# Two weight loads for the fourth layer move ahead of the second layer's output weights in SyncE's DMA queue

**Profile.** How to read it: one execution, slowest core, us unless ns; L and a number is a source line. 1 busy time by engine, 2 the same in 40 slices (tenths; PEclk the granted TensorE clock), 3 DMA queues, 4 the chain that set the end, 5 groups by cost and what they waited for, 6 DMA issues and landing times.

```text
span 294.4 us, 4520 instructions; the slowest of 8 cores (285.6 to 294.4 us)
## 1 busy us (share of the span) xinstructions
PE 261.5 (89%) x1698; PEld 206.1 (70%) x1698; DVE 171.1 (58%) x434; ACT 149.3 (51%) x266; POOL 62.4 (21%) x83
## 2 busy tenths in 40 slices
PE   6999999879988899806999999998886999899996
PEld 6777676448988755705999899995465884574655
DVE  4160568994766657062367798669895325933411
ACT  1334457866347466602576798795544322442521
POOL 2060356540220105006002101122042001320000
PEclk9999999999999999965599999999999999999999
DMA  7999999586003099970002000440660000000001
GB/s 147 302 317 344 342 284 194 176 270 224 3 0 145 16 302 227 325 274 0 2 0 72 24 1 2 144 141 3 220 263 1 2 0 0 0 2 0 0 1 36
DMA packets 7063, 35.38 MB, mean 120 GB/s; under 512 B 1313, under 2 KB 2593, under 8 KB 4674
## 3 DMA queue, kind: packets, MB, share of 16 engines
q1 hardware_dynamic: 7042, 35.10, 38.4%
HBM read 34.84 MB, written 0.26 MB: 119 GB/s over the span
## 4 chain that ended last, share of the span: by engine, by line
PE 64%; DVE 12%; DMA 8%; ACT 6%; issue 5%; POOL 3%; SPq 1%; DVEq 0%; ACTq 0%; POOLq 0%
PE ps_out L817 12%; DMA arena_c<-in_f_d 8%; PE ps_out L632 6%; PE ps_piece L584 5%; PE ps_piece L558 4%; PE ps_piece L642 3%; PE ps_score L1014 3%; PE ps_out L1033 3%; PE ps_extra L651 2%; PE ps_extra L1014 2%; POOL arena_d L411 2%; PE ps_score L970 2%; PE ps_extra L970 2%; PE ps_piece L517 2%; PE ps_score L679 1%
## 5 line engine op out<-in xcount | busy, mean ns | idle before, releaser
L396 POOL TENSOR_TENSOR rstd<-var_eps,neghalf 128x1 f32<-128x1 f32 x20 | 11.5, 576 | 90.3 <-DVE var_eps L1401 88.4
L411 POOL TENSOR_TENSOR arena_d<-arena_d 96x512 f32<-96x512 f32 x16 | 20.2, 1269 | 31.6 <-DVE arena_d L1547 30.8
L402 POOL TENSOR_TENSOR attn_at<-attn_at,srec 128x512 f32<-128x512 f32 (+1 forms) x16 | 15.6, 988 | 30.5 <-DVE srec L1438 30.5
L1545 DVE TENSOR_TENSOR arena_d<-ps_extra,arena_d 96x512 f32<-96x512 f32 x16 | 10.9, 680 | 16.1 <-PE ps_extra L651 15.7
L1075 ACT ACTIVATE xnT<-ps_piece 128x256 f32<-128x256 f32 x16 | 6.0, 381 | 27.9 <-PE ps_piece L498 27.7
L1149 ACT ACTIVATE arena_a<-arena_a,first,lut_step 128x512 f32<-128x512 uint8 (+1 forms) x27 | 19.5, 773 | 0.0
L1075 ACT ACTIVATE arena_d<-ps_piece 128x512 f32<-128x512 f32 (+1 forms) x20 | 10.1, 504 | 17.5 <-PE ps_piece L642 8.4
L498 PE MATMUL ps_piece<-ident,xn 128*128 128x128 f32 x32 | 6.8, 295 | 12.3 <-DVEq L1413 10.5
L1149 ACT ACTIVATE values_at<-arena_a,first,lut_step 128x512 f32<-128x512 uint8 (+1 forms) x24 | 17.3, 757 | 0.1
L1139 ACT ACTIVATE attn_at<-attn_at 128x512 f32<-128x512 f32 (+2 forms) x20 | 10.8, 542 | 12.2 <-DVE attn_at L1431 12.2
L642 PE MATMUL ps_piece<-xnT,arena_a 128*128 128x256 f32 x64 | 15.7, 387 | 1.1 <-ACT c L1075 0.7
(11 more groups left out here) (263 smaller groups left out, 619.5 us busy)
## 6 DMA issues: line engine op xcount, KB each, us to landing
arena_b<-in_a_kcq SPq DMA_DIRECT2D x2, 2304.0 KB, 27.1
arena_b<-in_a_wq SPq DMA_DIRECT2D x4, 1024.0 KB, 11.5
arena_b<-in_a_wo SPq DMA_DIRECT2D x4, 1024.0 KB, 5.5
arena_a<-in_a_q SPq DMA_DIRECT2D x8, 448.0 KB, 14.5
arena_b<-in_f_gu SPq DMA_DIRECT2D x1, 2304.0 KB, 8.6
arena_a<-in_f_idx SPq DMA_DIRECT2D x1, 2144.0 KB, 10.1
arena_b<-in_a_wo SPq DMA_DIRECT2D x1, 2048.0 KB, 23.5
arena_c<-in_f_d SPq DMA_DIRECT2D x2, 1024.0 KB, 23.3
```

Of the source, the lines that this page charges most:

```text
L402: pool.tensor_tensor(a3, a3, srec[:, i, since:until].unsqueeze(2).broadcast_to([P, until - since, L]), ALU.mult)\
L411: pool.tensor_tensor(rot[:, h % ROTS], prod_cos[:, h % 2], prod_sin[:, h % 2], ALU.add).then_inc(rotated, 1)
```

**Starting point.**

| what | before |
|---|---|
| median of 3 runs | 296.74 us (295.88 to 296.84) |
| the profiled execution, its own time | 296.15 us |
| its span on the slowest core (core 4) | 294.4 us |
| spans of the cores, 0 to 7 | 294.2, 286.1, 289.9, 290.4, 294.4, 285.6, 288.2, 290.2 us |
| mean granted TensorE clock, cores 0 to 7 | 0.965, 0.988, 0.971, 0.976, 0.965, 0.988, 0.982, 0.982 |
| TensorE matmul busy | 261.5 us (89%) |
| VectorE, ScalarE, GpSimd busy | 171.1, 149.3, 62.4 us |
| bytes over DMA | 35.38 MB |

**Computes.**

```python
def xattn(x, kv_c, Wq, w_kc_q, w_kc_kv, W_qr, W_kr, Wo):      # layers 0, 1, 3
    q_hk = (x @ Wq.T).reshape(b, s, H, K)                     # H 16, K 128
    q_big = einsum('bshk,hkq->bshq', q_hk, w_kc_q)            # q 192
    kv_r = kv_c * cos + rotate_half(kv_c) * sin               # 64 rows of context
    q_r = einsum('bshq,hqr->bhsr', q_big, W_qr)
    k_r = einsum('bld,hdr->bhlr', kv_r, W_kr)
    attn = softmax(einsum('bhsr,bhlr->bhsl', q_r, k_r))
    ctx_lat = einsum('bhsd,hkd->bshk', einsum('bhsl,bld->bhsd', attn, kv_r), w_kc_kv)
    return ctx_lat.reshape(b, s, H * K) @ Wo.T

for n in range(4):
    x = x + tanh(g_xattn[n]) * xattn_n(layernorm(x), ...)
    x = x + tanh(g_ffn[n]) * ffn_n(layernorm(x), ...)
# ffn_0: ternary weights; ffn_1: four "thought" steps through d1 (256x1024) and
# d2 (1024x256), broadcast and gated; ffn_2: weights from a table of 16; ffn_3: experts
```

**Modification.** In SyncE's program the loads of `qk3` and `kcq3`, each with its own wait, now stand ahead of the two halves of `wo1`, where they stood behind them. No wait, size, buffer or other engine's program changes.

```diff
         for g in range(HALVES):
             sp.wait_ge(slot_used, 1 + g)
             load_half("wq", 1, g)
-        for g in range(HALVES):
-            sp.wait_ge(slot_used, 3 + g)
-            load_half("wo", 1, g)
         sp.wait_ge(qk_used, 1)
         load("qk3", wb["qk"], a["a3_qk"])
         sp.wait_ge(kcq_used, 1)
         load("kcq3", wb["kcq"], a["a3_kcq"])
+        for g in range(HALVES):
+            sp.wait_ge(slot_used, 3 + g)
+            load_half("wo", 1, g)
         sp.wait_ge(outs, 2 * TB)
         load("f1d", f1["d1"], a["f1_d1"])
         load("f1d", f1["d2"], a["f1_d2"])
```

**Effect.** Run time went down by 5.3%.

| what | before | changed |
|---|---|---|
| median | 296.31 us of 4 runs (295.80 to 296.84) | 280.56 us of 4 runs (280.36 to 280.78) |
| ratio | | 0.9468, 95% interval 0.9445 to 0.9491 |
| profiled execution, its own time | 296.15 us | 280.48 us |
| span of the slowest core | 294.4 us | 278.7 us |
| spans of the cores | 285.6 to 294.4 us | 277.7 to 278.7 us |

The kernel is 15.8 us faster, and the eight cores, which had been up to 8.8 us apart, now end within 1.0 us.

The account below looks back on a forecast made before the run. Bound by arrival of thought weights d1 and d2: without 10.3 us of wait and 6.5 us of low clock, the slowest core goes from 294.4 to about 277.6 us; plus 2.3 us to the median, 280.0 us, range 276.5 to 285.5 us.

Parts of the forecast that it names:

- The wait goes: 10.3 us: VectorE's whole wait for d2 ahead of its sum, before the second layer's residual addition, should go: 10.3 us.
- d2 lands near 114 us, from 235 GB/s: SyncE's queue moved 6,144 KB from 100.3 to 127.2 us; without 3,072 KB, d2 lands near 114 us, VectorE ready at 116.89.
- The clock stays up: 6.5 us: TensorE behind its transpose goes on almost without a pause, so 14.89 us at clock 0.56 lose 6.5 us more.
- Cores 1 and 5 lose less and come to the same 278 us: Cores 1 and 5, at 286.1 and 285.6 us with shorter wait and dip, come to about 278 us.
- 2.3 us between the span of the slowest core and the median: Added to the slowest core's forecast span of about 277.6 us to give the median, 280 us.
- The output weights behind the expansion weights still arrive in time: Second layer's output weights, needed at 99.56 us: first half arrives near 96 us at 235 GB/s, so no cost.
- The way to the other side: Slow moved loads hold output weights past 117 us; TensorE stands over 17 us in second layer's fold: about 300 us; slower 0.03.

Follow-up runs that it names:

- the last run: Changed kernel with the same 3,072 KB of rank and expansion weights loaded again ahead of d1: 292.14 to 296.13 us, ratio 0.9977 to the kernel before.
- the last two runs: Changed kernel again, no edit: 280.73 us, ratio 0.9505; and changed kernel with the moved 3,072 KB loaded twice: ratio 0.9977; both to the kernel before.

**Why the prediction was right, and which terms were off.**

The main cause of the 15.8 us is the place of d1 and d2, the thought weights, in SyncE's DMA queue. On core 4, the slowest before, whose span fell by 16.0 us, 10.2 us are a wait that is gone and 5.8 us are TensorE's clock, which no longer falls behind that wait. Before, 3,072 KB of weights that the fourth layer needs much later were issued just ahead of them, d2 landed 123 to 127 us into the span, and VectorE waited 6.4 to 10.3 us for it in front of the second layer's residual addition. With those 3,072 KB issued earlier, that wait is zero on all cores. With them loaded early and then a second time ahead of d1, the wait was 10.03 us again and the time was that of the kernel before (ratio 0.9977, 0.9857 to 1.0098). With nothing moved early but d1 and d2 put in front, most of the gain was there (ratio 0.958, 0.9461 to 0.9699). So the empty stretch of the queue was a place to put the bytes, and no gain was seen from it by itself, but for the 1.65 us that the slowest core waited for the expansion weights when these came last.

- *The wait goes: 10.3 us.* Right. On core 4 TensorE's transpose, which hangs on the addition, moved from 134.64 to 124.41 us, 10.2 us.
- *d2 lands near 114 us, from 235 GB/s.* Right within 1 us: on core 7 it landed near 115 us, and VectorE was ready at 117.2 us. The margin was 2 us, not the 3 us that the forecast had.
- *The clock stays up: 6.5 us.* The mechanism was right, the term a little too large: it measured 5.8 us (from the transpose to the end, 159.8 us before and 154.0 us now, core 4). The forecast took 14.89 us of busy time times (1 - 0.56), as if all of that busy time would shrink with the clock. With TensorE kept busy through the pause and VectorE's wait left in place, that stretch was 153.7 to 155.2 us on all cores: the term is the clock's. That its size came out so near has some luck in it: on five of the eight cores the same term was 1.2 to 1.9 us, on two of them behind pauses of 10.30 and 10.43 us, and it is the slowest core that has 5.8 us.
- *Cores 1 and 5 lose less and come to the same 278 us.* Right: from 286.1 and 285.6 to 278.2 and 278.3 us.
- *2.3 us between the span of the slowest core and the median.* A little too large. The forecast took it from the median of 296.74 us and the span of 294.4 us, which are not of one execution. The execution with that span took 296.15 us, 1.8 us more, and now it is 280.48 us against 278.7 us, again 1.8 us. The 0.5 us too much made up in part for a span that was forecast at 277.6 us and measured 278.7 us, so that 280.0 us against 280.56 us is nearer than the terms are.
- *The output weights behind the expansion weights still arrive in time.* Right in its outcome, mis-sized in its term. The expansion weights were to end near 91 us and the first half of the output weights near 96 us; by the trace of core 7 they landed 14.0 us behind an issue at 80.91 us, near 95 us, and 9.1 us behind 88.32 us, near 97.4 us. TensorE wants them at 99.94 us, so 2.5 us were left, not 3.5 us. 2,304 KB in 14.0 us are 169 GB/s, not the 235 GB/s that the forecast took from another stretch.
- *The way to the other side,* TensorE held by late output weights until past 117 us, did not come: the first half was there 2.5 us before it was wanted.

The Trainium skill, page "DMA: Bandwidth & Descriptors", section "Queues, rings and completion order", says that each DMA engine consumes a queue's descriptors in ring order. The traces agree: the landing of d2 followed the bytes ahead of it, 123 to 127 us with the 3,072 KB, near 115 us without.

Of the clock, the traces show that behind the pause of 10.47 us TensorE was granted 0.56 over 15.4 us, for the most part the lower of its two levels, 1.2 and 2.4 GHz, and that with products of ones in the pause core 4 ran at 1.00 over the same stretch while VectorE still waited 6.8 us for d2, and core 5 at 1.00 from 125 to 152 us with a wait of 9.96 us. The Trainium skill, page "TensorE: Matmul & The Clock Gate", section "What's actually happening", says that the low level is the default state and that activity releases it; the trace agrees, with these numbers.

What I did not foresee in the experiments was how the slowest of eight cores hides a term. With TensorE kept busy I expected 6 to 6.5 us and measured 1.9 us at a ratio of 0.9937 (0.9873 to 1.0001). The core with the latest d2 sets the time: VectorE waited 11.2 us there, the filler ended 2.46 us too soon, and its transpose started at 138.09 us. The term is seen in the cores' stretches behind the transpose, at most 155.2 us instead of 159.8 us, and not clearly in the median.

**What to carry to other kernels.**

In a queue that is served in order, look for bytes that nobody needs soon standing ahead of bytes that an engine is about to wait for, and price them by the rate of that very stretch: here 3,072 KB cost 10.2 us of waiting. Count what the pause does to TensorE's clock as a term of its own (5.8 us here), and expect that it can remain whole on the slowest core when the pause is merely shortened, as it did here when 768 KB alone were moved and the longest pause was 6.7 us instead of 10.5 us. Moving the waiting instruction behind the urgent ones helps only if nothing behind it is urgent as well: here that gained 1.4%, where on the same chip putting d1 and d2 first in the queue gained 4.2%, and the change itself 5.3%, or 5.0% when it was measured once more beside the last run.

**What the runs showed of the hardware that I had not expected.**

The cost of the low clock did not go by the length of the pause. In the kernel before, a pause of 6.70 us (core 2) left a stretch behind it of 159.3 us and one of 10.43 us (core 7) a stretch of 155.6 us, against 154.0 to 154.3 us with no pause. With the fourth layer's rank weights alone (768 KB) moved ahead, pauses of 5.87 and 6.07 us left 159.7 and 155.8 us. Above 154.0 us, each core came out at 1.2 to 2.0 us or at 5.3 to 5.8 us, in both kernels. The traces show that the two kinds differ in how long the clock stayed low. Two cores of the kernel before, with pauses of 10.47 and 10.43 us, cores 4 and 7:

```profile
140.00:145.00 5.00, 5.00 (x40) 4.66 (x40) 1.87 (x5) 1.33 (x3) 0.55 (x1) 0.50 0.00 0
...
140.00:145.00 5.00, 5.00 (x75) 4.54 (x72) 2.72 (x8) 3.35 (x6) 0.55 (x1) 1.00 0.01 3
```

Core 4 is still at the lower level there and finishes 40 matmuls; core 7 is back at the higher one and finishes 75. In this stretch the other cores with a long tail had 0.50 and 0.68, all others 1.00. Which of the two a core gets differs from run to run: core 0 had a mean clock of 0.965 to 0.988 in four executions of the kernel before on the chip of the last two runs. As the slowest of eight sets the time, the large one is mostly what is paid. What decides when the clock comes back stays open.

Cores that read the same weights at the same time did not get them at the same time. In the kernel before, d1 and d2 were issued from 101.27 us on core 5 and from 102.04 us on core 0, and d2 reached VectorE at 122.95 and at 127.24 us. With the change such a spread no longer shows in the spans, which are within 1.0 us: d2 is there on every core before VectorE asks for it.
